# A first graph stage in blocks of 4 destinations, with one-hots in two batches of 16 blocks

**Profile.** One profiled execution on the slowest core, in us unless ns is written; L12 is line 12 of the kernel. 1 busy time (PEld: TensorE's weight loads), 2 busy tenths in 40 slices (PEclk: granted clock), 3 DMA queues, 4 the chain that ended last, 5 costly groups with the idle time before them and its releaser, 6 DMA issues.

```text
span 3229.2 us, 58849 instructions
## 1 busy us (share of the span) xinstructions
PE 2696.8 (84%) x19240; PEld 2074.3 (64%) x19240; DVE 2169.9 (67%) x5361; ACT 996.3 (31%) x1518; POOL 968.4 (30%) x1006
## 2 busy tenths in 40 slices
PE   7756888888888899999999996577777877778778
PEld 7654666666666688888877774555555555555554
DVE  8768999999999533233344444567676776767775
ACT  0003444544544200000001111444344443444444
POOL 1460000000000000000000003777777676767750
PEclk9999999999999999999999997789999999999998
DMA  3115444444444588888866664466666565656654
GB/s 82 12 20 136 165 166 163 162 173 173 172 160 166 221 300 301 294 300 300 300 248 239 238 243 141 135 185 201 191 194 206 183 196 185 191 183 204 197 172 140
DMA packets 212761, 616.39 MB, mean 191 GB/s; under 512 B 53614, under 2 KB 144962, under 8 KB 181276
## 3 DMA queue, kind: packets, MB, share of 16 engines
q1 hardware_dynamic: 159100, 433.26, 38.9%
q0 software_dynamic: 46480, 123.70, 12.4%
q10 hardware_dynamic: 7056, 57.81, 5.1%
HBM read 526.13 MB, written 89.38 MB: 191 GB/s over the span
## 4 chain that ended last, share of the span: by engine, by line
PE 53%; DVE 18%; ACT 12%; issue 9%; POOL 6%; DVEq 1%; DMA 1%; ACTq 0%; POOLq 0%; SPq 0%
PE acc L1576 21%; PE pair L1610 6%; ACT r_l L775 6%; PE pair L1549 6%; DVE r_rows L1071 4%; PE acc L1534 4%; DVE sc L1150 4%; PE pair L1627 3%; POOL r_st L627 3%; ACT r_l L777 3%; POOL r_rows L655 2%; ACT L720 2%; DVE r_rows L1148 2%; PE psA L1473 1%; PE psA L1599 1%
## 5 line engine op out<-in xcount | busy, mean ns | idle before, releaser
L655 POOL DMA_INDIRECT r_rows<-kv_tab,idx_cur x882 | 835.7, 947 | 310.3 <-issue 265.9
L1576 PE MATMUL acc<-r_zq,r_rows 128*128 128x256 f16 x7203 | 820.3, 273 | 6.4 <-DVE r_zq L987 6.4
L1576 PEld LDWEIGHTS acc<-r_zq,r_rows 128*128 128x128 bf16 x7203 | 710.0, 99 | 105.2 <-issue 10.8
L637 POOL DMA_DIRECT2D kv_tab<-store x49 | 26.5, 542 | 1695.8 <-DVE store L1098 1661.0
L1549 PE MATMUL pair<-r_rows 128*128 128x392 bf16 x1568 | 360.9, 347 | 99.6 <-DVE r_rows L1071 80.2
L1071 DVE TENSOR_SCALAR r_rows<-iota_b,comb_cur 128x392 bf16<-128x392 f16 x1568 | 429.9, 316 | 2.3 <-PE pair L1549 2.2
L1610 PE MATMUL pair<-r_zq,r_l 128*128 (+1 forms) x1764 | 251.9, 301 | 180.7 <-DVE r_rows L1148 108.9
L725 ACT CAST r_zq<-pair 128x784 bf16<-128x784 f32 x392 | 315.1, 815 | 214.2 <-PE pair L1549 213.6
L1610 PEld LDWEIGHTS pair<-r_zq,r_l 128*128 128x128 f32 x1764 | 229.1, 209 | 213.3 <-DVE r_rows L1148 99.2
L1627 PE MATMUL pair<-r_oh,r_w 128*128 128x512 bf16 (+1 forms) x1716 | 365.9, 369 | 0.0
L1549 PEld LDWEIGHTS pair<-r_rows 128*128 128x128 bf16 x1568 | 189.8, 150 | 245.3 <-DVE r_rows L1071 219.2
(11 more groups left out here) (214 smaller groups left out, 3164.1 us busy)
## 6 DMA issues: line engine op xcount, KB each, us to landing
r_rows<-adj SPq DMA_DIRECT2D x147, 1568.0 KB, 6.9
adj<-r_zq SPq DMA_DIRECT2D x49, 1568.0 KB, 5.1
r_oh<-adj SPq DMA_DIRECT2D x132, 512.0 KB
r_rows<-in_edge_attr ACTq DMA_DIRECT2D x49, 1152.0 KB, 5.1
r_tab<-drow_tab SPq DMA_DIRECT2D x49, 576.0 KB, 4.4
r_rows<-kv_tab,idx_cur POOLq DMA_INDIRECT x882, 2.8
r_rows<-adj SPq DMA_DIRECT2D x12, 640.0 KB, 4.5
kv_tab<-store POOLq DMA_DIRECT2D x49, 128.0 KB, 6.1
```

The source lines that it names most:

```text
L655: pool.indirect_dma_start(rows[:, w.mod(2), k * D2:(k + 1) * D2], None, kv_tab, bass.IndirectOffsetOnAxis(ap=idx_cur[:, w.mod(2), k:k + 1] ...
L1576: m = mm(acc[:, G.mod(2), 0:width], aslot[:, G.mod(3), s, :], z[:, s, :], start=(s == 0), stop=(s == NW - 1))
```

**Timings so far.**

| what | before |
|---|---|
| median of 3 runs | 3230.82 us |
| profiled execution, its own time | 3231.1 us |
| its span in the trace | 3229.2 us |
| TensorE busy | 2696.8 us (84%) |
| VectorE busy | 2169.9 us (67%) |
| ScalarE busy | 996.3 us (31%) |
| GpSimd busy | 968.4 us (30%) |
| from 500 to 800 us, in the first stage | TensorE 260.3, VectorE 290.4, ScalarE 148.8 us |

**Task.**

```python
def _L0(x, edge_index, edge_attr, W1, b1, gamma, beta, prelu_a, W2, b2):
    summed = segment_sum(edge_attr, dst); cnt = segment_sum(1, dst)
    agg = summed / maximum(cnt, 1)
    h = concatenate([x, agg], axis=1) @ W1 + b1          # 256 hidden features
    h = (h - mean(h)) * rsqrt(var(h) + 1e-5) * gamma + beta
    h = where(h >= 0, h, prelu_a[0] * h)
    return h @ W2 + b2
...
x = layernorm(x + _L0(...))
x = layernorm(x + _L1(...))   # 3 propagations over the adjacency, then x @ W.T
x = layernorm(x + _L2(...))   # attention over the edges, 8 heads
x = layernorm(x + _L3(...))   # edge embedding, neighbour sum, two products
```

**Change tried.** Blocks have 4 destinations and up to 128 edges: 32 blocks per window with one product of 196 columns each. Both one-hots are made for 16 blocks by one instruction (two batches per window, of 2048 and 3136 elements a partition), from pair-interleaved index patterns. Four blocks are copied out of PSUM by one ScalarE instruction of 784 elements, as large as before. VectorE's pieces of `e` and `f` stand between and behind the batches. The output product of `f` is issued behind block 16 of `w`. Scale, shift and PReLU of the hidden row move behind its transposition, to four ScalarE activations and one VectorE instruction; the biases enter as three bf16 parts. The block tables are made in two halves, the second one inside the stage's third pass. A GpSimd pattern (`rep_a`, line 645) is gone, with two smaller ones made earlier. In the attention stage all windows are written out in place of a loop, and ScalarE's copy of the gather indices for two windows on comes ahead of the transposed one-hot.

```diff
-BN, BT = 8, 2
+BN = 4
...
-RING = 4
+HALF = NCH // 2
+QB = 16
+NQ = WB // QB
+EV = 4
...
@@ ScalarE
-            def count_pair(w, q):
-                act.wait_ge(s_blk, w.v * WB + 2 * q + 2 + RING)
...
+            def count_blocks(w, q):
+                act.wait_ge(s_blk, w.v * (WB // EV) + q + 1 + WB // EV)
+                v = abuf[:, w.mod(2), :, q * EV * BN:(q + 1) * EV * BN].rearrange("p w (b n) -> p b w n", n=BN)
+                c = pair[q % 2][:, :, :].rearrange("p k (h c) -> p (k h) c", h=2)[:, :, 0:BW]
+                copy(v, c.rearrange("p b (w n) -> p b w n", n=BN)).then_inc(s_evac, 1)
...
-                    copy(hT[:, :, :], psB[:, 0:2 * P].rearrange("p (a n) -> p a n", n=P)).then_inc(s_tc, 1)
+                    act.wait_ge(s_hT, f.v + 1)
+                    for a in range(2):
+                        h = psB[:, a * P:(a + 1) * P]
+                        nc.scalar.activation(hp[:, a, :], h, ACT.Relu, bias=beta[:, a:a + 1], scale=gamma[:, a:a + 1]).then_inc(s_half, 1)
+                        nc.scalar.activation(hn[:, a, :], h, ACT.Identity, bias=beta_n[:, a:a + 1], scale=gamma_n[:, a:a + 1]).then_inc(s_half, 1)
...
-                for q in range(WB // 2):
-                    if e is not None and q == 2:
-                        act.wait_ge(s_mm, e.v * 2 + 1)
+                for q in range(WB // EV):
+                    if e is not None and q == 1:
+                        act.wait_ge(s_mm, e.v + 1)
                         copy(hneg, psA[:, D2:2 * D2]).then_inc(s_xw, 1)
...
-                    if f is not None and q == 1:
+                    if f is not None and q == 4:
                         std_of(f.v * 2 + 2)
-                    if e is not None and q == 4:
-                        std_of(e.v * 2 + 1)
+                    if e is not None and q == 5:
+                        hidden_std(e.v * 2 + 1)
...
+                if ahead == 2:
+                    indices(w.plus(2))
                 if e is not None:
                     std_of(VAR2 + e.v + 1)
                 if ahead:
                     transposed_onehot(w.plus(1))
-                if ahead == 2:
-                    indices(w.plus(2))
...
@@ VectorE
-            for c in range(NCH):
-                dve.wait_ge(s_pack, NCH * BR * 16)
...
+            def tables(half):
+                dve.wait_ge(s_pack[half], HALF * BR * 16)
...
+            tables(0)
...
+            def lo_onehots(w, q):
+                at = w.v * WB + q * QB
+                dve.wait_ge(s_blk, w.v * (WB // EV) + (q + 1) * (QB // EV))
+                V.tensor_tensor(loh[:, q * QB // 2:(q + 1) * QB // 2, :, :],
+                                lo_t[:, bass.ds(at, QB)].rearrange("p (b t) -> p b t", t=2).unsqueeze(2).to_broadcast([P, QB // 2, P, 2]),
+                                rep_lo[:, :, :].unsqueeze(1).to_broadcast([P, QB // 2, P, 2]), ALU.is_equal).then_inc(s_coh, 1)
...
+            def l0(w, e, f, link, hidden):
...
+                batch(lo_onehots, 0)
+                batch(comb_onehots, 0)
+                if f is not None:
+                    transposed_hidden(f)
                 if w is not None:
                     dve.wait_ge(s_edge, w.v + 1)
                     onehot(w, iota_f[:, :]).then_inc(s_oh0, 1)
...
+                step(ends)
+                step(hid)
+                step(ends)
+                step(hid)
+                batch(lo_onehots, 1)
+                step(ends)
+                step(hid)
+                batch(comb_onehots, 1)
+                step(ends)
+                step(hid)
+                step(ends)
+                step(hid)
+                step(ends)
+                step(ends)
...
@@ TensorE
+            def l0(w, e, f, tables=None):
                 for b in range(WB):
+                    if f is not None and b == QB:
+                        l0_out(f)
                     if w is not None and b == WB // 2:
                         pe.wait_ge(s_oh0, w.v + 1)
                         pe.wait_ge(s_ea[w.mod(2)], (w.div(2) + 1) * 16)
                         l0_features(w, 0, KM)
                     if w is not None:
...
+                        if b % EV == 0:
+                            pe.wait_ge(s_evac, w.v * (WB // EV) + b // EV + 1)
+                        if b % QB == 0:
+                            pe.wait_ge(s_coh, w.v * (2 * NQ) + 2 * (b // QB + 1))
+                        at = b % 2 * 256
+                        m = mm(pair[(b // EV) % 2][:, b // 2 % 2, at:at + BW], loh[:, b // 2, :, b % 2], coh[:, b // 2, :, b % 2],
+                               start=True, stop=True)
...
-                l0_features(w, KM, K - 4)
-                if e is not None:
-                    l0_out(e, 5)
-                l0_features(w, K - 4, K)
+                l0_features(w, KM, K)
```

More of the change, by code:

```diff
@@ L53 @@
 ROW = 32
-BR = BT * P // ROW
+BR = P // ROW
 ER = -(-E // ROW) + BR
-CW = 7
-NCH = NW // CW
-CB = CW * WB
-RING = 4
+CB = 112
+NCH = NB // CB
+HALF = NCH // 2
+QB = 16
+NQ = WB // QB
+EV = 4
 ZS = 64.0
-FAR = 1024.0
+FAR = 8192.0
 RW = -(-E // CHUNK)
@@ L146, in skewed, with skewed_twice @@
     body(None, W(0, NW - 1, 0))
-def skewed_twice(eng, body):
+def skewed_twice(eng, body, tables, tables_ready=None):
     body(W(0, 0, 0), None, None)
     body(W(0, 1, 0), W(0, 0, 0), None)
-    with eng.Fori(0, (NW - 3) // 2) as i:
+    tables()
+    body(W(0, 2, 0), W(0, 1, 0), W(0, 0, 0))
+    body(W(0, 3, 0), W(0, 2, 0), W(0, 1, 0))
+    if tables_ready is not None:
+        tables_ready()
+    with eng.Fori(0, (NW - 5) // 2) as i:
         for h in range(2):
-            body(W(i, h + 2, 2), W(i, h + 1, 2), W(i, h, 2))
+            body(W(i, h + 4, 2), W(i, h + 3, 2), W(i, h + 2, 2))
     body(W(0, NW - 1, 0), W(0, NW - 2, 0), W(0, NW - 3, 0))
@@ L170, in attention @@
 def attention(eng, body):
[L172 to L179, removed]
+    for w in range(NW):
+        c = (w - 5) // CHUNK_W
+        body(W(0, w, 0), W(0, w - 1, 0) if w else None, W(0, c, 0) if w >= 5 else None, (w - 5) % CHUNK_W, min(2, NW - 1 - w))
     body(None, W(0, NW - 1, 0), None, 0, 0)
@@ L309, in build @@
         need, at = carve(r_zq, at, (RW + 1,))
[L311 to L314, removed]
+        w1a, w1b, hbuf, hneg = (r_l0[:, D2 * i:D2 * i + D2] for i in range(4))
+        w2a, w2b = (r_l0[:, 4 * D2 + D * i:4 * D2 + D * i + D] for i in range(2))
+        hT = r_l0[:, 5 * D2:6 * D2].rearrange("p (a n) -> p a n", n=P)
+        hn, at = carve(r_l0, 6 * D2, (2, P))
+        hp, at = carve(r_l0, at, (2, P))
+        assert at <= K * P + D
+        bias, at = carve(r_l0, 6 * D2, (D2 + D,), F32, 3)
+        rest, at = carve(r_l0, at, (D2 + D,), F32, 3)
+        assert at <= K * P + D
+        part_a, _ = carve(r_l0, 2 * D2, (D2 + D,), BF16, 3)
+        part_b, _ = carve(r_l0, 3 * D2, (D2 + D,), BF16, 3)
         src_all = sb("src_all", [P, NW, K], I32)
@@ L325, in build @@
         iota_f = sb("iota_f", [P, P])
-        iota_b = sb("iota_b", [P, BW], F16)
+        gamma = sb("gamma", [P, 2])
+        beta = sb("beta", [P, 2])
+        gamma_n = sb("gamma_n", [P, 2])
+        beta_n = sb("beta_n", [P, 2])
+        pos = sb("pos", [P, 1])
+        bias3 = sb("bias3", [3, D2 + D], BF16)
+        ones3 = sb("ones3", [3, P], BF16)
+        stats_h = sb("stats_h", [P, 6])
+        mv_h = sb("mv_h", [P, 2])
+        std_h = sb("std_h", [P, 1])
+        rstd_h = sb("rstd_h", [P, 1])
         ident = sb("ident", [P, P])
@@ L397, in build @@
         s_first = sem("first_edges_ready"); s_offw = sem("offsets_written"); s_offr = sem("block_offsets_loaded")
-        s_rowi = sem("block_rows_ready"); s_pack = sem("block_edges_gathered")
+        s_rowi = sem("block_rows_ready"); s_pack = [sem(f"block_edges_gathered{i}") for i in range(2)]
         s_comb = sem("block_tables_ready"); s_ct = sem("block_tables_transposed"); s_ctc = sem("block_tables_copied")
@@ L620, in _ @@
             nc.gpsimd.iota(iota_f[:, :], pattern=[[1, P]], base=0, **small).then_inc(s_rep, 1)
-            nc.gpsimd.iota(iota_b[:, :], pattern=[[1, BW]], base=0, **small).then_inc(s_rep, 1)
+            nc.gpsimd.iota(rep_lo[:, :, :], pattern=[[1, P], [0, 2]], base=0, **small).then_inc(s_rep, 1)
+            nc.gpsimd.iota(rep_c[:, :, :], pattern=[[1, BW], [0, 2]], base=0, **small).then_inc(s_rep, 1)
             pool.wait_ge(s_rowi, 1)
@@ L698, in _, with copy_tables @@
             copy(tot[:, :], psB[0:NW, 0:WB]).then_inc(s_totc, 1)
-            for c in range(NCH):
[L700 to L704, removed]
             act.wait_ge(s_clip, 1)
             nc.scalar.activation(clip[:, :, :], clip[:, :, :], ACT.Sqrt).then_inc(s_sqrt, 1)
+            def copy_tables(half):
+                for n, (table, a, b) in enumerate(TABLE_COPIES):
+                    act.wait_ge(s_ct, half * 4 + n + 1)
+                    at = (half * HALF + a) * CB
+                    copy((comb_t, lo_t)[table][:, at:at + (b - a) * CB], (psA if n % 2 == 0 else acc[:, 0, :])[:, 0:(b - a) * CB]).then_inc(s_ctc, 1)
```

(170 more changed lines are left out.)

200 lines of the change are left out of this document (49 added, 151 removed).

**Forecast.** VectorE was taken to bound the first stage, with a ring of waits limiting the gain; 70 us there, 29 in setup net of tables given back and 10 in attention made 109 us, so 3122 us, range 3020 to 3200.

**Effect.** Run time went down by 2.9%.

The kernel with the change takes 3137.25 us (median of four runs, 3135.35 to 3139.35) beside 3230.62 us before: a ratio of 0.971, 95% interval 0.9693 to 0.9727, or about 93 us less. The profiled execution took 3139.35 us with a span of 3137.7 us, 91.5 us less than the span before.

A forecast was written before the change was run, and what follows sets the result against it.

The forecast's parts named there:

- three terms: Whole kernel: first stage 70 us less, setup 29 us net of 9 given back, attention stage 10 us; together 109 us.
- Setup: Before the first stage: half the gather, seven chunks per instruction and no late GpSimd pattern save 38 us.
- First stage: 49 windows at 15.2 us save about 70 us; the second half's tables inside the stage give back about 9 us.
- 1850 forecast: First stage, VectorE: each of two 3136-element one-hot instructions takes about 1.85 us at the old rate per element.
- 11 forecast: First stage: VectorE's work per window falls to some 11 us.
- 5.1 and 1.2 us: First stage, VectorE per window: one-hots 3.7 us in place of 8.8; scale, shift and PReLU save roughly 1.2 us.
- The ring of waits: First stage: VectorE waits for the output product behind two evictions, then for an eviction and square root; about 2 us each.
- the size of the pass: First stage: one window takes 14.5 to 16 us, taken as 15.2 us, where it took 16.66 us.
- the tables' second half: First stage: block tables made inside the stage give back about 9 us of the setup gain.
- Attention: Attention stage, paced by GpSimd's gathers: may gain 10 us.
- The rival named for a slower kernel: First stage: innermost pairs halve the batches' rate, adding about 6 us VectorE work per window; about 3305 us; slower chance 0.12.

**Why the prediction held in its time and not in its terms.**

The prediction gave 3122 us with a range of 3020 to 3200; measured is 3137 us. The direction and the range held. Of the three terms setup came as forecast, the first stage gave 43.5 us less than forecast (17.5 in place of 61), and the attention stage 27 more (37 in place of 10). The two errors partly cancelled, so that the sum came within 16 us is in good part luck.

- **Setup: 38 us were forecast, 39.1 came.** The forecast was that the stage would start sooner because the tables no longer wait for the whole gather, take fewer instructions, and a late GpSimd pattern is gone. The first feature one-hot moved from 264.0 to 224.9 us: 20 us since the tables start earlier, 16 since those made ahead of the stage take 7.8 us and not 23.8, 3 behind them. With the first tables made to wait for the whole gather, the start went back by 23 us and the time from 3137.3 to 3157.0 us, so this wait is the largest part of it.
- **First stage: 70 us less, with 9 us given back, were forecast; 17.5 us came.** The work of VectorE per pass (one window of 128 destinations) came out as forecast: the batches of 3136 elements take 1771 ns each (1850 forecast), and its busy time per pass is 208.9/300 x 16.07 = 11.2 us (11 forecast). The 11 does not follow from the forecast's own terms, though: 5.1 and 1.2 us off the 16.1 us of work per pass before (290.4/300 x 16.66) leave 9.8 us, and the work fell by 4.9 us and not 6.3. The ring of waits was right in kind too: VectorE waits for the output product, which waits for ScalarE's second eviction (its copy of the counts out of PSUM), and for the square root. The step that failed is the size of the pass, given as 15.2 us; it is 16.07 us. The wait for the output product is 2.98 us and not 2, because ScalarE stands 1.16 us at the issue of the next window's edge load, ahead of the second eviction. With that issue moved two evictions on, the wait fell to 1.7 us, the passes to 14.86 us and the kernel to 3084.5 us.
- **The first two passes of that stage: 9 us more were forecast for the tables' second half, 17.3 came.** They take 47.2 us where two took 29.9. The tables take 7.8 us of that loss (9 forecast); the forecast left out that TensorE waits 9.49 us there for its first edge rows, and the two together come to the 17.3 us lost. That load is issued 1.1 us behind the start of the first feature one-hot, where before it was issued 2.0 us ahead of it, and TensorE begins on its rows 13.4 us after the issue. With the gather finished before the stage the wait was 9.32 us, so the gather does not make it; an earlier issue was not tried.
- **Attention: 10 us were forecast, 37 came.** The forecast named GpSimd's gathers as what paces this stage, and gave no price to the written-out windows, which are the cause. With the loop of eight windows put back alone the kernel took 3178.4 us; with the late index copy put back alone, 3128.9 us, so the early copy won nothing. At the loop's four turns back the gathers lost 28 of the 37 us: the trace shows VectorE standing 4.6 to 5.3 us with nothing released, and slower products behind it (20 of them 4.63 us at a granted clock of 0.50, in place of 2.67 us at 1.00). What the other windows lost, some 8 us, is not traced to a cause.
- **The rival named for a slower kernel did not happen.** It was that instructions whose innermost run is a pair would go at half the rate. They take 1771/3136 = 0.56 ns per element, the f32 one-hot of the same stage 2552/2304 = 1.11 ns. By the Trainium skill, "VectorE: DVE Perf Modes", section "Mode 2×_1P — pack two bf16 into one 32-bit read", two results per cycle need a 16-bit type and a step of one; the trace agrees, with the two rates just given.

The main causes of the measured 93 us, then: 39 us of earlier start of the first stage, 37 us from the attention stage's windows written out, 17.5 us from the first stage itself, less some 2 us lost elsewhere. The first stage gave so little although VectorE's busy time fell by 28% (290.4 to 208.9 us of 300), because the output product was placed behind 16 blocks and hence behind the second eviction. With the same product issued behind 8 blocks, and nothing else moved, VectorE hardly waits for it (7.6 us in 300 in place of 56.6), a pass takes 13.57 us and the kernel 3024.0 us: the placement alone cost 113 us, more than the whole change won. The granted clock, 0.91 there after the change, is not what set the pass: at 0.95 a pass took 15.95 us with the change's own first stage and 14.86 us with the edge load issued later.

**What to carry to other kernels.**

When an engine that bounds a stage gets less work, write down the ring of waits that is left and time each of its links, the issue of a DMA on the evicting engine among them; then put what the next step waits for ahead of the evictions and not behind them. A small product's place among large batches can be worth more than the batches. And price a loop's turn from the trace: look for idle time that ends with nothing released, at distances of one loop body.

**What the runs showed of the hardware.**

- A turn of the loop of eight attention windows left VectorE idle for 4.93 us with nothing released, and GpSimd then waited 8.7 us for the next indices; with the windows written out no wait of GpSimd for indices was longer than 0.3 us. By the Trainium skill, "Runtime: NRT & Kernel Launch", section "Instruction fetch mechanics", a taken branch to code outside the fetched window stalls the engine until that code has come. The 4.93 us would be such a stall; that it is the fetch of instructions, no run here shows.
- TensorE's granted clock from 500 to 800 us was 0.99 before, 0.91 after, and 0.97 with the output product behind 8 blocks, where TensorE was busy 229 of 300 us in place of 213. It was 0.95 in a kernel whose first stage has the same instructions as the one at 0.91. Of its two levels, 1.2 and 2.4 GHz, the lower one is seen in single stretches: 22 edge-feature instructions took 4.35 us at 0.61 in one and 2.64 us at 1.00 in another, and after 6.65 us in which TensorE stood idle at a turn of the loop it was 0.50.
- ScalarE stood 1.16 us between a copy and the next eviction where it issues the edge load, whose start it reads from a table; with the issue moved, a pass was 1.21 us shorter.
- ScalarE's activation of 128x128 out of PSUM, with scale and bias per partition, took 484 ns, and four in a row took 1.5 us (606.10 to 607.62); the plain copy of twice the elements out of PSUM took 372 ns.
